# H of the first step written into PSUM, on columns opened by products of 16-bit zeros

## The diff under test

H of the first step of graphs 0, 1, 2, 3, 6 and 7 is written to `u_ps` instead of SBUF. The columns are first opened by a product of zeros read as float16 (`start=True`), four between `weigh(4)` and `weigh(5)` and two in the first step; VectorE waits for them. The sum of the first step is then the one product of `plus_tanh`. Tanh reads H from PSUM in the first step too, and the waits for the folded weights are moved to behind `turn(0, 1)`.

```diff
+OPEN_ORDER = (0, 1, 2, 3, 6, 7)
...
             def h_of(i, g):
-                return u_ps[g] if g in IN_PSUM and i > 0 else H[:, j, e]
+                return u_ps[g] if g in IN_PSUM else H[:, j, e]
...
-                source = gt_of_duo[j] if j * DUO in IN_PSUM and i > 0 else H[:, j]
+                source = gt_of_duo[j] if j * DUO in IN_PSUM else H[:, j]
...
             def first_h(g):
...
-                ts(H[:, j, e], x1[:, j, e], mean_of(g), root_of(g), ALU.subtract, ALU.mult).then_inc(h_ready[g], 1)
+                if g in IN_PSUM:
+                    dve.wait_ge(opened, OPEN_ORDER.index(g) + 1)
+                ts(u_ps[g] if g in IN_PSUM else H[:, j, e], x1[:, j, e], mean_of(g), root_of(g), ALU.subtract,
+                   ALU.mult).then_inc(h_ready[g], 1)
...
-            for g in range(H_BANKS, GRAPHS):
+            no_bits = zeros[:].bitcast(F16)[:, 0:P]
+
+            def open_columns(g):
+
+                nc.tensor.matmul(u_ps[g], no_bits, no_bits, start=True, stop=True).then_inc(opened, 1)
+
+            weigh(4)
+            pe.wait_ge(x1_ready[0], 1)
+            pe.wait_ge(x1_ready[1], 1)
+            pe.wait_ge(h_copied, 6)
+            for g in (0, 1, 2, 3):
+                open_columns(g)
+            for g in (5, 6, 7):
                 weigh(g)
...
-            def first_h_plus_tanh(g):
-
-                j, e = divmod(g, DUO)
-                pe.wait_ge(h_ready[g], 1)
-                nc.tensor.matmul(u_ps[g], ident[:], H[:, j, e], start=True, stop=False)
-                pe.wait_ge(tanh_ready[g], 1)
-                nc.tensor.matmul(u_ps[g], ident[:], T[:, j, e], start=False, stop=True).then_inc(sum_ready[g], 1)
...
-            for g in (1, 0, 2, 3):
-                first_h_plus_tanh(g)
-            pe.wait_ge(w_eff_ready, 1)
-            pe.wait_ge(bt_copied, 1)
+            plus_tanh(0, 1)
             for i in range(STEPS):
-                if i > 0:
-                    for g in (0, 2, 3):
-                        plus_tanh(i, g)
+                for g in (0, 2, 3):
+                    plus_tanh(i, g)
+                if i == 0:
+                    for j in (2, 3):
+                        pe.wait_ge(x1_ready[j], 1)
+                    for g in (6, 7):
+                        open_columns(g)
                 turn_of_graph(i, 1)
-                if i > 0:
-                    plus_tanh(i, 6)
-                else:
-                    first_h_plus_tanh(6)
+                plus_tanh(i, 6)
                 turn_of_graph(i, 0)
...
                 turn(i, 1)
+                if i == 0:
+                    pe.wait_ge(w_eff_ready, 1)
+                    pe.wait_ge(bt_copied, 1)
```

More of the change, by code:

```diff
@@ L273, in build @@
         bt_copied = sem("bt_copied")
+        opened = sem("opened")
         b_raw_ready = sem("b_raw_ready")
@@ L845, in product @@
                                  skip_group_check=True).then_inc(product_ready[g], 1)
-            for g in (1, 0, 2, 3):
-                first_h_plus_tanh(g)
-            pe.wait_ge(w_eff_ready, 1)
-            pe.wait_ge(bt_copied, 1)
+            plus_tanh(0, 1)
             for i in range(STEPS):
-                if i > 0:
-                    for g in (0, 2, 3):
-                        plus_tanh(i, g)
+                for g in (0, 2, 3):
[5 more added lines that the diff above has]
+                        open_columns(g)
                 turn_of_graph(i, 1)
-                if i > 0:
-                    plus_tanh(i, 6)
-                else:
-                    first_h_plus_tanh(6)
+                plus_tanh(i, 6)
                 turn_of_graph(i, 0)
[L861 to L864, removed]
+                plus_tanh(i, 7)
                 turn(i, 1)
+                if i == 0:
+                    pe.wait_ge(w_eff_ready, 1)
+                    pe.wait_ge(bt_copied, 1)
                 turn(i, 2)
```

## The computation

```python
def _layernorm(x, axis=-1, eps=1e-05): ...            # no weights
def _L0_gnn_ref(x, adj, relation, weight, bias):      # relation: 0..4 per pair of nodes
    masks = (relation[None] == rel_ids[:, None, None, None]).astype(x.dtype)
    h = jnp.einsum('rbnm,bmd->rbnd', masks, x)
    return jnp.einsum('rbnd,rdo->bno', h, weight) + bias
def step(h, _):                                       # 30 times
    h = h + 0.01 * jnp.tanh(h)
    h = h * jax.nn.sigmoid(h)
    h = _layernorm(h, ln_w, ln_b)
    return jnp.einsum('bsc,dc->bsd', h, W) + b, None
x = x + _L0_gnn_ref(_layernorm(x), adj_unused, adj, weight, bias)
x = x + scan(step, _layernorm(x), length=30)
```

## The kernel as it stood

| | |
|---|---|
| time, median of 2 runs | 155.31 us (155.23 to 155.4) |
| the profiled execution | 155.23 us, its span 153.4 us on the slowest core |
| spans of the 8 cores | 152.4 to 153.4 us |
| granted TensorE clock, per core | 0.996 to 1.000 |
| TensorE, VectorE, ScalarE, GpSimd busy | 97%, 94%, 89%, 41% of the span |

### One profiled run, no edit

One profiled execution on the slowest core, in us unless ns is written; L12 is line 12 of the kernel. 1 busy time (PEld: TensorE's weight loads), 2 busy tenths in 40 slices (PEclk: granted clock), 3 DMA queues, 4 the chain that ended last, 5 costly groups with the idle time before them and its releaser, 6 DMA issues.

```text
span 153.4 us, 4249 instructions; the slowest of 8 cores (152.4 to 153.4 us)
## 1 busy us (share of the span) xinstructions
PE 148.7 (97%) x1212; PEld 140.2 (91%) x1212; DVE 143.7 (94%) x520; ACT 136.1 (89%) x533; POOL 62.3 (41%) x253
## 2 busy tenths in 40 slices
PE   7999999999999999999999999999999999999991
PEld 7968989999999999999999999999999999999991
DVE  0798999999999999999999999999999999999993
ACT  3475569999999999999999999999999999999990
POOL 4004716555533434443433344444343343444341
PEclk9999999999999999999999999999999999999999
DMA  4840000000000000000000000000000000000003
GB/s 121 211 96 4 2 0 0 4 4 0 0 2 4 2 0 0 4 2 0 0 6 2 0 2 4 0 0 6 0 2 0 4 0 0 2 9 0 0 0 137
DMA packets 1607, 2.43 MB, mean 16 GB/s; under 512 B 176, under 2 KB 816, under 8 KB 1584
## 3 DMA queue, kind: packets, MB, share of 16 engines
q1 hardware_dynamic: 1152, 1.64, 3.8%
q10 hardware_dynamic: 432, 0.52, 1.6%
HBM read 1.64 MB, written 0.52 MB: 14 GB/s over the span
## 4 chain that ended last, share of the span: by engine, by line
PE 80%; DVE 11%; DMA 2%; ACT 2%; issue 2%; POOL 0%; DVEq 0%; POOLq 0%
PE ps L844 35%; PE ps L827 25%; PE ps L833 15%; PE ps L838 4%; DVE st L528 3%; DMA x_in<-in_x 2%; DVE H L663 1%; DVE part L606 1%; DVE mask L619 1%; DVE o_sb L727 1%; DVE x L651 1%; DVE part L613 1%; ACT xn L419 1%; POOL xg L339 0%; DVE root L568 0%
## 5 line engine op out<-in xcount | busy, mean ns | idle before, releaser
L844 PE MATMUL ps<-w_eff,g_t 128*128 128x128 f32 x480 | 70.7, 280 | 0.0
L844 PEld LDWEIGHTS ps<-w_eff,g_t 128*128 128x128 f32 x480 | 60.5, 191 | 1.8
L827 PE MATMUL ps<-T,ident 128*128 128x128 f32 x348 | 56.2, 279 | 0.0
L727 DVE SCALAR_TENSOR_TENSOR ps<-ps,root,b_row 128x128 f32<-128x128 f32 x174 | 54.8, 345 | 0.1
L528 DVE BATCH_NORM_STATS2 st<-G 128x6 f32<-128x256 f32 x120 | 48.7, 427 | 1.1
L827 PEld LDWEIGHTS ps<-T,ident 128*128 128x128 f32 x348 | 47.8, 191 | 0.7
L470 ACT ACTIVATE T<-ps 128x128 f32<-128x128 f32 x174 | 44.8, 276 | 0.0
L382 POOL TENSOR_SCALAR factors<-st 128x8 f32<-128x8 f32 (+1 forms) x90 | 19.8, 220 | 54.5 <-DVE st L528 52.1
L488 ACT COPY g_t<-ps 128x256 f32<-128x256 f32 x120 | 41.6, 382 | 0.0
L833 PE MATMUL ps<-ident,G 128*128 128x128 f32 x180 | 33.6, 290 | 0.0
L479 ACT ACTIVATE G<-ps 128x256 f32<-128x256 f32 x60 | 23.4, 390 | 0.0
(11 more groups left out here) (61 smaller groups left out, 98.8 us busy)
## 6 DMA issues: line engine op xcount, KB each, us to landing
out<-o_sb SPq DMA_DIRECT2D x2, 256.0 KB, 2.3
adj_in<-in_adj ACTq DMA_DIRECT2D x2, 128.0 KB, 4.0
x_in<-in_x SPq DMA_DIRECT2D x2, 128.0 KB, 3.7
x_in<-in_x SPq DMA_DIRECT2D x1, 256.0 KB, 6.4
adj_in<-in_adj ACTq DMA_DIRECT2D x1, 256.0 KB, 6.6
gw_sb<-in_L_gnn_weight SPq DMA_DIRECT2D x1, 256.0 KB, 6.6
rows<-in_vectors SPq DMA_DIRECT2D x1, 256.0 KB, 7.2
fw_sb<-in_L_ffn_W SPq DMA_DIRECT2D x1, 64.0 KB, 7.0
```

The source lines that it names most:

```text
L727: done = stt(out=into, in0=result_ps[g], scalar=root_of(g), in1=x1b[:, j, e] if final else b_row[:], op0=ALU.mult, op1=ALU.add)
L827: nc.tensor.matmul(u_ps[g], ident[:], T[:, j, e], start=False, stop=True, skip_group_check=True).then_inc(sum_ready[g], 1)
L844: nc.tensor.matmul(result_ps[g], g_t[:, j, e], w_eff[:], start=False, stop=True, skip_group_check=True).then_inc(product_ready[g], 1)
```

## Forecast, written ahead of the run

VectorE's chain of waits was taken to bound the loop's start, then ScalarE; openings' delay of 0.15 to 0.35 us, less some hundredths, made net +0.1 to +0.3 us on 155.3: 155.45 us, range 154.9 to 155.9 us.

## Timing with the edit

Slower: a run takes 0.75% more time than it did.

| | before | after |
|---|---|---|
| time, median | 155.52 us (18 runs) | 157.13 us (19 runs) |
| ratio, 95% interval | | 1.0075 (1.0046 to 1.0103) |
| profiled execution: spans of the 8 cores | 152.4 to 153.4 us | 153.1 to 155.2 us |
| granted clock per core, same execution | 0.996 to 1.000 | 0.989 on core 5, else 0.996 to 1.000 |

What follows compares the result with a forecast made beforehand.

Steps and rivals of the forecast that it cites:

- TensorE has spare time there: From `add_gnn(2)` at 17.94 us to H of graph 6 at 22.04 us only VectorE's waits count; dropping four H products gains nothing.
- a slower start that upsets all 30 steps: Slow-side rival: later start upsets engine interleaving, 0.1 us a step, giving 158.4 us; chance 0.01 of slower by over 2%.
- The two late products: H products of graphs 6 and 7, after 22.04 us, some 0.22 us of issue each: dropping them starts the last pair no sooner.
- some hundredths: Small gain expected because ScalarE reads H from PSUM, set against the delay by the openings.
- The openings delay `add_gnn(2)`: Four openings before `weigh(5)`, estimated at 0.24 to 0.44 us, delay `add_gnn(2)` and VectorE's later work by 0.15 to 0.35 us.
- the 0.1 us of slack: Gap between the end of `weigh(5)` near 17.84 us and the start of `add_gnn(2)` at 17.94 us, before the change.
- H written to PSUM should cost VectorE nothing.: Writing H of the first step to PSUM was given no added VectorE time.

## Afterwards

### Why the prediction was wrong

**The main cause.** The change takes from TensorE what kept it busy while VectorE makes the last H values. In the kernel after, TensorE is idle for 1.30 us there (the hole), where the kernel before was idle for 0.35 us, and 0.2 to 1.1 us behind the hole the granted clock of some cores drops to 0.50, which is 1.2 GHz, for about 3 us (a fall). On such a core ten instructions took 2.34 us for 1.28 us, the first step took 1.58 us longer, and the core ended at 155.2 us where the others ended at 153.1 to 154.1 us. There was a core with a fall in 18 of 31 executions of the kernel after, and in 7 of 80 of the kernel before. As the slowest of eight cores sets the time, the median rose to 157.13 us from 155.52 us: the 11 executions with a fall have a median of 157.21 us, and the 6 in which no core fell or ended above 154.8 us have 155.82 us. With ten instructions put into the hole to fill it, and nothing else changed, the kernel took 155.77 us, and its one fall in 10 executions was at 10 to 14 us, in another place. With the four openings moved behind the products that VectorE waits for, the same instructions left a hole of 1.03 us: no fall in 12 executions and 155.45 us, for 7 in 12 and 156.51 us with the openings in their first place, on the same chip. In the kernel before with nothing but the H products left out, the hole was 1.12 us, there was no fall in 10 executions, and it took 155.1 us; with one more VectorE instruction ahead of the last H the hole was 1.32 us, 8 of 12 executions had a fall, and it took 156.33 us, without any opening and without H in PSUM.

The Trainium skill, "TensorE: Matmul & The Clock Gate", Part 1 ("What's actually happening"), says that the clock gate has two states, 1.2 and 2.4 GHz, that the lower one is the default, and that activity releases it; it also says that the moment of a change isn't tied to the start of the kernel. The trace agrees with the two levels (0.50 and 1.00 in the windows), and that the same hole of 1.30 us made core 5 fall and not core 1 goes with the last point.

**"TensorE has spare time there, so the four H products of graphs 0 to 3 that the change drops bring nothing."** True of their gain: with all six H products left out and nothing else changed, undisturbed cores (no fall, and an end below 154.8 us) ended at 152.8 us for 152.9 us. This is also the step that failed. Spare time was taken as free; that a longer idle stretch is itself a cost was not asked, and on a core with a fall it cost 1.58 us. The list of rivals had a slower start that upsets all 30 steps, and no loss of clock. The loop was not upset: from the addition of tanh in the second step to the end it is 126.7 us, on the core with the fall as on one without, for 126.8 us in the kernel before.

**The two late products are off the path, as ScalarE works without a gap behind the tanh of graph 6.** Nearly so. In the kernel before with all H products left out, the first addition of tanh on VectorE and the second were 4.31 us apart for 4.40 us, so 0.09 us came back of the 0.44 us that the products take. In the kernel after it is 4.21 us, 0.19 us less than before; the forecast counted some hundredths, and what gives the other 0.10 us wasn't tried.

**The openings delay `add_gnn(2)` by 0.15 to 0.35 us.** Right in size, though not as worked out. Four took 0.22 us of issue (from 16.61 to 16.84 us on core 5), just below the 0.24 to 0.44 us estimated, and `add_gnn(2)` started 3.77 us behind `add_gnn(0)` for 3.49 us, 0.28 us later: the 0.1 us of slack that the forecast took off did not soften it. With the openings behind `weigh(5)` it was 3.48 us. What was missed is that this delay also makes the hole longer, 1.30 us and not 1.03 us.

**"H written to PSUM should cost VectorE nothing."** Wrong by 0.06 us for each of six: 406 ns for 346 ns. The `scalar_tensor_tensor` of the loop takes 345 ns into PSUM and 343 ns into SBUF, but it reads PSUM in either case. The first H is a `tensor_scalar` from SBUF, and for that the destination counts. The Trainium skill, "VectorE: DVE Perf Modes", "Why PSUM operands drop a tier", says that any PSUM operand keeps float32 at the plain rate, with PSUM's single read port as the reason; "The perf-mode tier table" there has `tensor_scalar` on float32 in SBUF at twice it. Here PSUM is written and not read. The trace agrees in direction only: 406 ns against 332 to 346 ns is far from twice.

**The sum.** Forecast was +0.1 to +0.3 us. The steady part is 0.28 + 0.39 - 0.19 = 0.48 us, and undisturbed cores show 0.4 to 0.5 us (153.3 to 153.4 us for 152.9 us). So even without a fall the time would have been above the forecast's sum, by the writes of H. The rest of the measured 1.2 us (0.75% of 155.5 us) goes with the falls.

**What stays open.** In a few executions of nearly every kernel one core ends above 154.8 us with a mean clock of 1.000 (4 cores in 19 executions after, 2 in 30 before on another chip); no trace here caught one, and they are not explained. Nor did a trace catch a fall of the kernel before. Whether the one idle stretch counts or the idle time in sum isn't settled: a wait of 0.20 us ends 0.7 us ahead of the holes of 1.03 and 1.30 us, one of 0.32 us ends 0.6 us ahead of those of 1.12 and 1.32 us, and on the core of the filled kernel that fell at 10 to 14 us, TensorE had waited 1.11 us and then 0.83 us. How the clock depends on what TensorE does between holes wasn't tried.

### What to carry to other kernels

Work taken from an engine that waits anyway gains nothing, and on TensorE it can cost: look at how long the idle stretch becomes, not only at whether the work was on the path. Here a hole of 1.03 or 1.12 us brought no fall in 22 executions, and one of 1.30 or 1.32 us brought one in 26 of 43, for which the core ended some 1.3 to 1.8 us later (medians). So a few filling products, or moving four instructions behind the one that someone waits for, were worth more than the products that the change saved. With eight cores, look at the clock and span of each one over many executions: a fall on one core in twelve moves the median of the whole, and a single profile can miss it or blame it on the code around.

### What was not expected of the hardware

- 1.30 to 1.32 us of idle TensorE, between stretches of work, were followed by a granted clock of 0.50 for about 3 us on some core in 26 of 43 executions; 1.03 and 1.12 us were not, in 22 executions of 8 cores.
- Cores with the same hole do not fall together: 21 of the 248 cores in the 31 executions of the kernel after did, and 22 of 96 in the 12 of the kernel before with the H products left out and a hole of 1.32 us.
- A `tensor_scalar` of 128x128 float32 out of SBUF costs 346 ns into SBUF and 406 ns into PSUM; a `scalar_tensor_tensor` that reads PSUM costs 343 and 345 ns.
